# New orders for the five engines, and one sine product in place of two, in a kernel of Mamba and local attention

### Which function is being tuned?

```python
def rotate_half(x):
    x1, x2 = jnp.split(x, 2, axis=-1)
    return jnp.concatenate([-x2, x1], axis=-1)
...
q = l2norm(q) * qs
k = l2norm(k) * ksc
q = q * cos * scale + rotate_half(q) * sin * scale
k = k * cos / scale + rotate_half(k) * sin / scale
o = local_attention(q, k, v)          # windows of 128 tokens, 8 heads of 64
...
def step(h, inp):                     # the Mamba scan
    a_t, bx_t, c_t = inp
    h = a_t * h + bx_t
    y_t = jnp.einsum('bdn,bn->bd', h, c_t)
    return (h, y_t)
```

### What was edited?

In `rotate` the two products of 256 elements, one for each half of the heads, become one product of 512 elements which reads the halves of each head in swapped order. All orders (first, steady and last pass, for TensorE, VectorE, ScalarE, GpSimd and the queue of transfers) hold the same stages in new places. The orders of VectorE and GpSimd in the steady pass are shown as examples.

```diff
 DVE_ORDER = """
-+scan +scan +scan o(6) m(7,0) m(7,1) +turn(q,0) m(7,2) m(7,3) +turn(k,0) +scan rinv(7) +scan o(7) +scan
-stats(3) +scan +scan +m(0,0) +m(0,1) +turn(q,1) +m(0,2) +m(0,3) +scan gate(1) +scan h(3,0) h(3,1) +scan
-+turn(k,1) h(3,2) +rinv(0) h(3,3) +scan h(3,4) h(3,5) +scan +scan branch(0) +scan +scan +scan branch(1)
...
-+h(2,0) +h(2,1) +h(2,2) +h(2,3) +h(2,4) +h(2,5) +scan +scan +gate(0)
++scan +scan +scan m(7,0) o(6) m(7,1) +turn(q,0) m(7,2) m(7,3) +scan +turn(k,0) rinv(7) +scan o(7) +scan
+stats(3) +scan +scan +m(0,0) +m(0,1) +turn(q,1) +m(0,2) +m(0,3) gate(1) +scan +scan h(3,0) +scan h(3,1)
++turn(k,1) +rinv(0) h(3,2) h(3,3) +scan h(3,4) +scan h(3,5) +scan branch(0) +scan +scan +scan branch(1) +scan
...
++h(2,2) +h(2,3) +h(2,4) +h(2,5) +scan +gate(0) +scan
 """
 POOL_ORDER = """
-add(30) scan +scan add(31) +rot(q,0) +turn(q,0) +rot(k,0) merge(1) +turn(k,0) +add(0) +add(1) +scan stats(3)
-+q(1) +scan +skip(0) +scan +add(2) +add(3) +scan +rot(q,1) +rot(k,1) +add(4) +q(2) +add(5) +scan +turn(q,1)
...
-+merge(0) +add(27) +stats(2) +turn(q,7) +rot(q,7) +rot(k,7) +scan ++q(0) +add(28) +add(29) +turn(k,7) +scan
-+carry2 +scan
+add(30) scan add(31) +rot(q,0) +turn(q,0) +scan +rot(k,0) merge(1) +scan +turn(k,0) +add(0) +add(1) stats(3)
++q(1) +skip(0) +scan +add(2) +scan +add(3) +rot(q,1) +rot(k,1) +add(4) +scan +q(2) +add(5) +scan +turn(q,1)
...
++scan +add(27) +stats(2) +turn(q,7) +rot(q,7) +rot(k,7) +add(28) +scan +add(29) ++q(0) +scan +turn(k,7) +scan
++carry2
 """
...
                 src = bank(it, (name, a))[:, :].rearrange("p (h d) -> p h d", d=DH)
+                halves = bank(it, (name, a))[:, :].rearrange("p (h b d) -> p h b d", b=2, d=DH // 2)
                 cos = tabs[:, 2 * i:2 * i + 1, :].to_broadcast([P, HEADS, DH])
-                lo = tabs[:, 2 * i + 1:2 * i + 2, 0:DH // 2].to_broadcast([P, HEADS, DH // 2])
-                hi = tabs[:, 2 * i + 1:2 * i + 2, DH // 2:DH].to_broadcast([P, HEADS, DH // 2])
-                out = rot[:, i, :].rearrange("p (h d) -> p h d", d=DH)
+                sin = tabs[:, 2 * i + 1, :].rearrange("p (b d) -> p b d", b=2).unsqueeze(1).to_broadcast([P, HEADS, 2, DH // 2])
+                out = rot[:, i, :].rearrange("p (h b d) -> p h b d", b=2, d=DH // 2)
...
-                dve.tensor_tensor(out[:, :, 0:DH // 2], src[:, :, DH // 2:DH], lo, ALU.mult)
-                dve.tensor_tensor(out[:, :, DH // 2:DH], src[:, :, 0:DH // 2], hi, ALU.mult)\
-                   .then_inc(sine_ready.sem, 1)
+                dve.tensor_tensor(out, halves[:, :, ::-1, :], sin, ALU.mult).then_inc(sine_ready.sem, 1)
```

More of the change, by code:

```diff
@@ L79 @@
[L79 to L87, removed]
+heads(7) o(6,3) s(7,0) +q(0) s(7,1) +k(0) pT(7,0) wo(6) pT(7,1) pT(7,2) o(7,0) pT(7,3) o(7,1) o(7,2) rb(7)
+o(7,3) wo(7) sh(3) +v(0) +heads(0) +q(1) +s(0,0) hT(3) +s(0,1) h(3,0) h(3,1) +dt(1) +k(1) h(3,4) h(3,2) h(3,3)
@@ new lines @@
++pT(0,0) h(3,5) out(0) +pT(0,1) w2(3) +rb(0) +o(0,0) out(1) +pT(0,2) +o(0,1) +pT(0,3) +heads(1) +q(2) +z(0)
++k(2) +z(1) +z(2) +s(1,0) +s(1,1) +o(0,2) +z(3) +pT(1,0) +pT(1,1) +v(1) +o(0,3) +pT(1,3) +pT(1,2) +v(2)
++o(1,0) +o(1,1) +rb(1) +o(1,2) +o(1,3) +wo(0) +q(3) +heads(2) +wo(1) +s(2,0) +s(2,1) +sh(0) +pT(2,0) +k(3)
++pT(2,1) +pT(2,3) +v(3) +pT(2,2) +o(2,0) +o(2,1) +hT(0) +o(2,2) +o(2,3) +h(0,0) +h(0,1) +h(0,2) +h(0,3)
++h(0,4) ++xnT(0) +h(0,5) +heads(3) +rb(2) +w2(0) +s(3,0) ++xnT(1) +s(3,1) +wo(2) ++in(0) +pT(3,1) +x2T(0)
@@ new lines @@
++pT(3,0) +pT(3,2) +q(4) +o(3,0) +o(3,1) +k(4) +o(3,2) +rb(3) +pT(3,3) ++in(1) +o(3,3) ++in(2) +wo(3) ++in(3)
++sh(1) ++conv(0) ++conv(1) +q(5) +heads(4) +hT(1) +k(5) +h(1,2) +h(1,0) +h(1,3) +h(1,1) +h(1,4) +h(1,5) ++xdbl
++v(4) +s(4,0) +s(4,1) +w2(1) +pT(4,1) +pT(4,0) +heads(5) +x2T(1) ++dt(0) +pT(4,2) +pT(4,3) +s(5,0) +q(6)
++o(4,0) +o(4,1) +k(6) +s(5,1) +o(4,2) +o(4,3) +v(5) +rb(4) +pT(5,1) +pT(5,0) +pT(5,2) +pT(5,3) +rb(5) +o(5,0)
++o(5,1) +wo(4) +o(5,2) +o(5,3) +v(6) +wo(5) +sh(2) +heads(6) +q(7) +s(6,0) +k(7) +hT(2) +s(6,1) +h(2,1)
@@ L88 @@
++pT(6,0) +h(2,0) +h(2,2) +h(2,5) +h(2,3) +h(2,4) +o(6,0) +pT(6,3) +pT(6,1) +rb(6) +pT(6,2) +v(7) +w2(2)
++o(6,1) +o(6,2)
 """
 DVE_ORDER = """
[L90 to L93 removed]
@@ new lines @@
++scan +scan +turn(q,2) +turn(k,2) +m(1,0) +m(1,1) +m(1,2) +m(1,3) +scan +scan +rinv(1) +o(0) ++norm(0)
+++norm(1) +u(1) +scan +scan +o(1) +scan +turn(q,3) +m(2,0) +m(2,1) +m(2,2) +m(2,3) +stats(0) +scan +turn(k,3)
++scan +scan +scan +scan +h(0,0) +h(0,1) +scan +h(0,2) +h(0,3) +rinv(2) +h(0,4) +h(0,5) +scan +scan +scan +o(2)
++m(3,0) +m(3,1) +m(3,2) +m(3,3) +scan +scan +scan +rinv(3) +scan +turn(q,4) +turn(k,4) +o(3) +scan +scan
++stats(1) +scan +scan +scan +scan +turn(q,5) +turn(k,5) +scan +scan +h(1,0) +h(1,1) +h(1,2) +h(1,3) +scan
@@ L102 @@
++h(1,4) +h(1,5) +scan +m(4,0) +m(4,1) +scan +m(4,2) +m(4,3) +scan +scan +rinv(4) +scan +m(5,0) +m(5,1) +scan
++turn(q,6) +m(5,2) +m(5,3) +turn(k,6) +scan +rinv(5) +o(4) +scan +scan +o(5) +scan +scan +stats(2) +scan
++m(6,0) +m(6,1) +turn(q,7) ++u(0) +turn(k,7) +m(6,2) +m(6,3) +scan +scan +scan +h(2,0) +h(2,1) +rinv(6)
++h(2,2) +h(2,3) +h(2,4) +h(2,5) +scan +gate(0) +scan
 """
 ACT_ORDER = """
-+dA heads(7) +dA +q(0) v(7) e(7,0) e(7,1) +k(0) pT(7,0) e(7,2) e(7,3) pT(7,1) pT(7,2) pT(7,3) rb(7) +dA +dA
@@ L120 @@
-+h(2,1) +h(2,2) +h(2,3) +h(2,4) +h(2,5) +rb(6) +turn(q,7) +turn(k,7) ++dA ++dA +pT(6,1) +pT(6,2) +w2(2)
-+pT(6,3)
+heads(7) +dA v(7) +q(0) +dA e(7,0) e(7,1) +k(0) e(7,2) pT(7,0) e(7,3) pT(7,1) pT(7,2) +dA pT(7,3) rb(7) +dA
++turn(q,0) wo(6) wo(7) +dA +turn(k,0) +heads(0) +q(1) hn(3) +v(0) hT(3) +e(0,0) +dA +e(0,1) +dA +dA +e(0,2)
+last(3) +e(0,3) h(3,0) h(3,1) +dt(2) +k(1) +dt(3) h(3,2) h(3,3) h(3,4) h(3,5) +dA +dA +dA +dA +pT(0,0) +dA +dA
+w2(3) +pT(0,1) +turn(q,1) +dA +turn(k,1) +dA +rb(0) +pT(0,2) +heads(1) +pT(0,3) +dA +dA +q(2) +z(0) +start(0)
@@ new lines @@
++k(2) +z(1) +start(1) +z(2) +dA +e(1,0) +e(1,1) +e(1,2) +dA +pT(1,0) +e(1,3) +dA +pT(1,1) +v(1) +dA +z(3)
++pT(1,2) +pT(1,3) +turn(q,2) +turn(k,2) +rb(1) +dA +heads(2) +q(3) +v(2) +dA +wo(0) +dA +wo(1) +skip(1)
++e(2,0) +e(2,1) +e(2,2) +e(2,3) ++xn(0) +k(3) +pT(2,0) +pT(2,1) +hn(0) +pT(2,2) +pT(2,3) +hT(0) +dA +v(3) +dA
++dA +h(0,0) +h(0,1) +turn(q,3) +h(0,2) +h(0,3) +turn(k,3) +h(0,4) +h(0,5) +dA +dA +last(0) ++xnT(0) +heads(3)
++dA +dA +rb(2) ++xn(1) +dA +dA ++xnT(1) +w2(0) +e(3,0) +e(3,1) +e(3,2) +e(3,3) +x2T(0) +pT(3,0) +pT(3,1)
@@ new lines @@
++wo(2) ++in(0) +pT(3,2) +q(4) +dA +dA +dA +k(4) +pT(3,3) +rb(3) +dA +dA +wo(3) +dA ++in(1) ++in(2) ++in(3) +dA
++turn(q,4) +turn(k,4) +hn(1) ++silu(0) ++silu(1) +q(5) +hT(1) +last(1) +heads(4) +k(5) +dA +dA +dA +h(1,0)
++h(1,1) +h(1,2) +h(1,3) +h(1,4) +h(1,5) +dA +dA ++xdbl +v(4) +turn(q,5) +turn(k,5) +dA +dA +e(4,0) +e(4,1)
++e(4,2) +e(4,3) +w2(1) +pT(4,0) +pT(4,1) +heads(5) +dA +dA +x2T(1) ++dt(0) ++dt(1) +q(6) +pT(4,2) +dA +pT(4,3)
++k(6) +e(5,0) +e(5,1) +e(5,2) +e(5,3) +rb(4) +dA +pT(5,0) +v(5) +pT(5,1) +pT(5,2) +rb(5) +dA +pT(5,3)
@@ L122 @@
++turn(q,6) +dA +wo(4) +turn(k,6) +wo(5) +dA +v(6) +dA +dA +heads(6) +dA +q(7) +hn(2) +k(7) +hT(2) +e(6,0)
++e(6,1) ++skip(0) +pT(6,0) +e(6,2) +e(6,3) +dA +dA +dA +dA +h(2,0) +h(2,1) +h(2,2) +h(2,3) +last(2) +h(2,4)
++h(2,5) +turn(q,7) +turn(k,7) +pT(6,1) ++dA +pT(6,2) ++dA +rb(6) +pT(6,3) +w2(2)
 """
 POOL_ORDER = """
-add(30) scan +scan add(31) +rot(q,0) +turn(q,0) +rot(k,0) merge(1) +turn(k,0) +add(0) +add(1) +scan stats(3)
-+q(1) +scan +skip(0) +scan +add(2) +add(3) +scan +rot(q,1) +rot(k,1) +add(4) +q(2) +add(5) +scan +turn(q,1)
@@ new lines @@
++q(3) +add(10) ++norm(0) +scan +rot(q,3) +turn(q,3) +stats(0) +scan +carry +add(11) ++norm(1) +rot(k,3) +scan
++scan +turn(k,3) +add(12) +q(4) +add(13) +scan +add(14) +scan +add(15) +add(16) ++halo +scan +add(17)
++turn(q,4) +rot(q,4) +rot(k,4) +scan +merge(0) +scan +skip(1) +turn(k,4) +stats(1) +scan +add(18) +add(19)
++scan +q(5) +rot(q,5) +rot(k,5) ++tail +turn(q,5) +add(20) +add(21) +scan +turn(k,5) +add(22) +scan +scan
++scan +q(6) +add(23) +add(24) +rot(q,6) +rot(k,6) +scan +q(7) +add(25) +turn(q,6) +turn(k,6) +scan +add(26)
@@ L140 @@
++bc(5) ++x(0) +k(2) ++x(1) +bc(6) +w2(0) +q(3) +k(3) +q(2) +bc(7) +bc(8) +q(6) +k(4) +bc(9) +bc(10) +bc(11)
++q(1) +v(3) ++v(0) +bc(12) +w1(1) +v(1) +bc(13) +k(5) +wol(1) +k(6) +bc(14) +bc(15) +v(6) +v(4) ++xdbl +y(0)
++q(7) +w2(1) +k(7) ++bc(0) +v(7) +q(4) ++k(0) +xres(0)
 """
 PE_FIRST = """
-xnT(0) q(0) xnT(1) k(0) in(0) in(1) in(2) in(3) conv(0) conv(1) xdbl dt(0) heads(0) q(1) k(1) z(0) s(0,0)
-s(0,1) pT(0,0) v(0) pT(0,1) z(1) z(2) z(3) heads(1) k(2) q(2) dt(1) o(0,0) s(1,0) s(1,1) pT(0,2) pT(0,3)
@@ L149 @@
[L149 to L152, removed]
+xnT(0) q(0) xnT(1) k(0) in(1) in(0) in(2) in(3) conv(0) conv(1) heads(0) xdbl q(1) k(1) dt(0) s(0,0) z(0)
@@ new lines @@
+s(0,1) v(0) pT(0,0) pT(0,1) z(3) q(2) z(1) z(2) k(2) heads(1) dt(1) o(0,0) s(1,0) o(0,1) s(1,1) rb(0) pT(0,2)
+pT(1,1) pT(0,3) pT(1,0) o(0,2) o(0,3) pT(1,2) pT(1,3) v(1) k(3) heads(2) o(1,0) o(1,1) rb(1) q(3) wo(0) o(1,2)
```

(89 more changed lines are left out.)

155 lines of the change are left out of this document (37 added, 118 removed).

### What did one profiled run look like?

The page is one execution under the profiler, slowest core; times in us unless marked ns, Lnnn a source line. Parts: engine busy times, 40 slices in busy tenths (PEclk is TensorE's granted clock), DMA queues, the critical chain, the costliest instruction groups (busy, mean ns, idle before and its releaser), DMA issues. The chain is left out here.

```text
span 2088.5 us, 44037 instructions
## 1 busy us (share of the span) xinstructions
PE 1899.0 (91%) x14080; PEld 1330.6 (64%) x14080; DVE 1850.7 (89%) x2502; ACT 1675.5 (80%) x4124; POOL 1165.1 (56%) x1214
## 2 busy tenths in 40 slices
...
GB/s 156 175 215 207 182 241 229 182 202 232 199 258 162 190 269 182 228 204 214 227 215 194 205 234 220 236 171 207 226 207 254 166 190 265 171 210 228 209 141 48
DMA packets 131860, 425.52 MB, mean 204 GB/s; under 512 B 13584, under 2 KB 34832, under 8 KB 113072
## 3 DMA queue, kind: packets, MB, share of 16 engines
...
## 5 line engine op out<-in xcount | busy, mean ns | idle before, releaser
L761 DVE TENSOR_TENSOR_SCAN hb<-dA,state,hb 128x512 f32<-128x512 f32 x512 | 639.7, 1290 | 3.7 <-ACT dA L937 3.7
L937 ACT ACTIVATE dA<-dt_sb,par 128x512 f32<-128x512 f32 x512 | 350.9, 729 | 57.7 <-DMA ysum<-dA 56.4
L1157 POOL COPY state<-hb 128x2 f32<-128x2 f32 x256 | 241.1, 942 | 276.1 <-DVE hb L761 275.9
L1173 POOL DMA_DIRECT2D ysum<-dA x256 | 223.1, 892 | 298.9 <-DVE dA L768 173.8
L754 DVE TENSOR_TENSOR hb<-u_sb,bc 128x1024 f32<-128x1024 f32 x256 | 316.3, 1235 | 5.3 <-POOL state L1157 4.1
L768 DVE TENSOR_TENSOR dA<-hb,bc 128x1024 f32<-128x1024 f32 x256 | 318.7, 1245 | 0.0
L1499 PE MATMUL ring<-hT,w 128*128 128x256 f32 x1280 | 293.4, 386 | 8.8 <-ACT hT L1085 4.3
L1039 ACT ACTIVATE rot<-rot,rnorm 128x64 f32<-128x64 f32 x1024 | 255.5, 338 | 57.0 <-POOL rnorm L1242 49.9
L1499 PEld LDWEIGHTS ring<-hT,w 128*128 128x128 f32 x1280 | 242.0, 192 | 56.8 <-ACT hT L1085 14.8
L1242 POOL TENSOR_TENSOR rnorm<-rnorm,powers 128x8 f32<-128x8 f32 x128 | 262.3, 2049 | 23.5 <-POOL rnorm L1239 22.0
L1064 ACT ACTIVATE probs<-ring,nmax 128x256 f32<-128x256 f32 x512 | 235.0, 483 | 26.1 <-DVE nmax L843 25.0
(11 more groups left out here) (122 smaller groups left out, 3533.3 us busy)
## 6 DMA issues: line engine op xcount, KB each, us to landing
bc<-bc_rows SPq DMA_DIRECT2D x128, 1024.0 KB, 6.1
ysum<-dA POOLq DMA_DIRECT2D x256, 512.0 KB, 8.2
rot<-sq POOLq DMA_DIRECT2D x128, 256.0 KB, 6.8
...
```

Of the source, the lines that this page charges most:

```text
L761: dve.tensor_tensor_scan(hb[:, k % H_RING, :], dA[:, k % DA_RING, :], hb[:, k % H_RING, :], state[:, k:k + 1], ALU.mult, ALU.add).then_inc ...
L937: act.activation(dA[:, k % DA_RING, :], dt_sb[:, j, :], ACT.Exp, scale=par[:, C_ALOG + n:C_ALOG + n + 1]).then_inc(dA_ready.sem, 1)
L1157: pool.tensor_copy(state[:, 2 * m:2 * m + 2], hb[:, slot:slot + 2, T - 1]).then_inc(state_saved.sem, 1)
```

### What were the times without the change?

| what | value |
|---|---|
| median of 3 runs | 2089.02 us (2087.57 to 2095.54) |
| the profiled execution's own time | 2090.28 us |
| its span in the profile | 2088.5 us |
| TensorE busy | 1899.0 us, 91% |
| VectorE busy | 1850.7 us, 89% |
| ScalarE busy | 1675.5 us, 80% |
| GpSimd busy | 1165.1 us, 56% |
| granted TensorE clock | 0.984 |
| DMA | 425.52 MB, mean 204 GB/s |

### Faster or slower?

New time over old: 1.0053, so slower.

The changed kernel takes 2100.25 us (median; 2092.12 to 2113.03) against 2089.02 us: a ratio of 1.0053, with a 95% interval of 1.0036 to 1.0070. It is slower by about 11 us. The profiled execution is the shortest of its 15: 2092.12 us, with a span of 2090.3 us, so a second profile is told of further down.

A forecast was written before the change was run, and what follows sets the result against it. VectorE and TensorE were taken to share the limit in the steady passes. From 2089 us, 14 us for the joined product and 12 us for the new orders were subtracted, giving 2063 us, between 2036 and 2092.

The forecast's parts named there:

- The joined product takes 680 ns in place of 828: VectorE's sine products in `rotate`: one 680 ns product replaces two of 414 ns, saving 148 ns, 128 times, or 18.9 us.
- Some 14 of these 18.9 us: VectorE's time saved on sine products: some 14 of 18.9 us shorten the kernel, since most of its order runs back to back.
- close a fifth of VectorE's waits: New orders cut VectorE's waits for scores and shifted half, some 60 us over the span, by a fifth: 12 us.
- The way to the other side: ScalarE's doubled waits for `ysum` transfers reach the scans, adding some 44 us: 2114 us; slower by over 0.5% had chance 0.16.

### Why was the prediction wrong?

The kernel got slower by 0.53% (2100.25 against 2089.02 us, interval 0.36 to 0.70%); 2063 us had been forecast, with a range of 2036 to 2092. The main cause is the new order of the first pass, which costs about 1.1% or 23 us: with the old first orders put back, and all else new, the kernel took 2082.82 us (0.9952 of the kernel before) where the changed kernel took 2107.39 us on the same chip (1.0060).

- *The joined product takes 680 ns in place of 828.* Right: 680 ns in the trace, 148 ns less, 128 times. The Trainium skill, page "VectorE: DVE Perf Modes", section "The TRN2 errata — SBUF-src ops pay a fixed extra latency per instruction", holds that an instruction of VectorE pays a fixed cost beside the cost of its elements. The trace agrees: two products of 414 ns became one of 680.
- *Some 14 of these 18.9 us (128 times 148 ns) count as time.* Wrong, and the first step that failed: the term was too large. With the joined product alone the kernel took 2088.87 us against 2092.92, a ratio of 0.9980 (0.9958 to 1.0002), so 4 us or so, and perhaps none. Six chunks of the steady part became 3.2 us shorter (1488.3 us against 1491.5) where VectorE had 14.2 us less of products; the rest became idle time. The prediction had said that such work counts only as far as TensorE lets it, but no row stood behind the 14. That VectorE hardly waits before its scans had been taken as a sign that it sets the pace; but it waits elsewhere, and TensorE was busy 236.75 of 250 us, VectorE 232.21.
- *The orders take no work away and close a fifth of VectorE's waits, 12 us more.* Wrong, and the step that cost most. The two waits counted on, VectorE's for the scores and for the shifted half, did not close: 28.6 us in 1000 before and 28.9 after. And the orders were treated as one thing, judged by the waits of the steady part. They are three: by the runs with parts put back, one after another, the first pass loses about 23 us, the steady passes about 16, and the last wins about 22, each known to some 7 or 8 us (an estimate from the intervals of the ratios). The new orders without the joined product were not run.
- *The way to the other side: ScalarE's exponentials wait longer for the landing of the transfers into `ysum`, by some 44 us.* The right transfers, but another wait. The 44 us were twice the 22.1 us of a stretch of 1000 us; over the span this wait was 56.4 us, and it fell to 31.9. What rose is the wait ahead of their issue, GpSimd's for VectorE's product: 173.8 to 297.4 us over the span, with 15.91 us of it at the one transfer of the first pass that has the rotation's transfer behind it. The total is no measure of the loss, as it still was 270.3 us with the first orders put back; the one long wait is.

How two words make this stall was shown by moving them. VectorE's new order has 37 scan steps ahead of the query rotation of window 4 where the old one had 38, and the 38th makes the product that GpSimd sends ahead of the rotated queries; it came at 192.79 us, where it had come at 177.57. And TensorE projects the keys of that window six stages later, so that VectorE, at its heads product, waits 8.03 us in front of that same step. With the step put back GpSimd's wait fell to 0.39 us and the ratio to 1.0020. With the keys put back alone it was 1.0039, with GpSimd's wait still 15.32 us. With both it was 0.9962 (0.9942 to 0.9981), within the interval of the whole first pass put back (0.9926 to 0.9978), though the first keys of chunk 1 still came 8 us later than there. What holds these 8 us is open; placing the heads of window 4 earlier as well did not bring them back. What in the steady orders costs the 16 us is open: the six chunks took 1489 to 1504 us in the profiles with them, and 1488 to 1492 us without. The last pass is shorter mostly by TensorE's idle time, 39.6 us before and 29.8 with the new last orders alone. Which wait it got rid of is open: GpSimd's wait for landings into `ysum` fell from 19.4 to 3.5 us in that stretch, but its wait for VectorE rose from 24.8 to 41.8, and no run changed one of them by itself.
